# Ranking edges two tiles at a time, attention moved into the degree stage, and load, normalisation and edge keys in one block

### What does this kernel compute?

```python
xn = _layernorm(x, axis=-1)                                  # x: 6250 x 256
x = x + gnn(xn, edges) + mix(xn[None])[0]
x = x + ffn(_layernorm(x, axis=-1)[None])[0]
# inside gnn: (row, col) are the edges and one loop per node
deg = segment_sum(ones_like(row), row);  dinv = rsqrt(deg);  norm = dinv[row] * dinv[col]
out = segment_sum((x @ W)[col] * norm[:, None], row) + b     # three times, with relu
# inside mix: 4 heads of 32
k = softmax(keys, over the nodes)
context = einsum('bhld,bhle->bhde', k, v);  out = einsum('bhde,bhld->bhle', context, q)
```

### Which lines change?

`load` takes in `norm` and the computation of the edge keys, and x comes in four transfers with a semaphore each. The key of an edge is now twice its source tile less its parity, so one ACT pair per two tiles gives a mask that holds 1 for an edge of the first tile, 1024 for one of the second and 0 elsewhere; one scan counts both at once, and the last column of the scan gives both totals, so there is no separate counting pass. Starts of groups are not known during the scan: per five pairs small operations make them from the totals, POOL writes them as scaled identity matrices ("diagonals", four per pair, two limbs for two tiles), and PE multiplies them with the masks and adds all pairs up in PSUM; at the end the starts are added to the packed counts. Attention's projection and sum move from the second ranking pass into the degree steps of `place`, with the projection of a pair issued one pair ahead; ACT gives 4 of its 22 loop columns per step to DVE. The diff, cut to its core:

```diff
-LOOP = 64
-BY_ACT = 22
+LOOP, NO_TILE = 64, 56
+BY_ACT = 18
...
-            sp.dma_start(k.acc[:, 0:TILES - 1, 0:D],
-                         a["x"][0:(TILES - 1) * P, :].rearrange("(t p) d -> p t d", p=P)).then_inc(s_x, 16)
             sp.wait_ge(s_pad, 3)
             for edge, name in ((k.edge[7], "src"), (k.edge[8], "dst")):
                 sp.dma_start(edge.bitcast(I32)[0:REST, FULL:FULL + 1], a[name][EP * FULL:EDGES].rearrange("(p c) -> p c", c=1)
                              ).then_inc(s_e, 16)
+            for q in range(XPARTS):
+                at, end = x_part(q)
+                sp.dma_start(k.acc[:, at:end, 0:D], a["x"][at * P:end * P, :].rearrange("(t p) d -> p t d", p=P)
+                             ).then_inc(k.rows_moved[q], 16)
...
+            dve.wait_ge(s_e, 64)
+            link(dve.tensor_scalar(tmp, src, SHIFT, None, ALU.logical_shift_right))
+            link(dve.tensor_copy(hi, tmp))
+            link(dve.tensor_tensor(equal, src, dst, ALU.is_equal))
+            link(dve.scalar_tensor_tensor(out=hi, in0=equal, scalar=float(LOOP), in1=hi, op0=ALU.mult, op1=ALU.add))
+            link(dve.tensor_scalar(tmp, tmp, 1, None, ALU.bitwise_and))
+            link(dve.tensor_copy(equal, tmp))
+            link(dve.scalar_tensor_tensor(out=key, in0=hi, scalar=2.0, in1=equal, op0=ALU.mult, op1=ALU.subtract))
+            link(dve.tensor_scalar(tmp, src, P - 1, None, ALU.bitwise_and))
+            link(dve.tensor_copy(lo, tmp))
+
+            link(dve.tensor_scalar(tmp, dst, 8, None, ALU.logical_shift_left))
+            link(dve.tensor_copy(val, tmp))
+            link(dve.scalar_tensor_tensor(out=val, in0=val, scalar=1.0, in1=lo, op0=ALU.add, op1=ALU.add))
+            link(dve.tensor_copy(packed, val))
+
+            for t in range(TILES):
+                for q in range(XPARTS):
+                    if t == x_part(q)[0]:
+                        dve.wait_ge(k.rows_moved[q], 16)
+                if t == TILES - 1:
+                    dve.wait_ge(s_x, 16)
+                dve.bn_stats(k.stats[:, t, :], k.acc[:, t, 0:D]).then_inc(s_stats, 1)
...
     def project(self, pe, t):
-        if t == 0:
-            pe.wait_ge(self.s_negated, 1)
-            pe.wait_ge(self.s_preset, 5)
-            pe.wait_ge(self.s_kept, TILES)
-        if t >= 2:
-            pe.wait_ge(self.s_split, 2 * (t - 1))
+        if t >= 4:
+            pe.wait_ge(self.s_split, 2 * (t - 3))
...
     def split(self, act, t):
         act.wait_ge(self.s_projected, t + 1)
         if t >= 2:
             act.wait_ge(self.s_summed, t - 1)
-        act.activation(self.exp[s], self.k.bank[4 + s][:, 0:P], ACT.Exp).then_inc(self.s_split, 1)
-        act.activation(self.val[s][:, 0:P], self.k.bank[4 + s][:, P:D], ACT.Copy).then_inc(self.s_split, 1)
+        act.activation(self.exp[s], self.k.bank[t % 4][:, 0:P], ACT.Exp).then_inc(self.s_split, 1)
+        act.activation(self.val[s][:, 0:P], self.k.bank[t % 4][:, P:D], ACT.Copy).then_inc(self.s_split, 1)
...
-    def second_pass(self, pe):
-        self.project(pe, 0)
-        for t in range(TILES):
-            if t < TILES - 1:
-                self.project(pe, t + 1)
-            self.sum(pe, t)
+    def pair(self, i):
+        return range(2 * i, min(2 * i + 2, TILES))
...
 def place(k, a):
         @block.scalar
         def _(act):
             act.activation(placing.numbers, k.iota[:, :], ACT.Copy).then_inc(placing.s_deg, 1)
+            for i in range(PAIRS):
+                placing.loops_by_scalar(act, i)
+                for t in k.context.pair(i):
+                    k.context.split(act, t)
+            placing.root(act)
             act.wait_ge(s_norm, 1)
             for h in range(HID // DH):
                 b = slice(h * DH, (h + 1) * DH)
...
         @block.tensor
         def _(pe):
+            for t in k.context.pair(0):
+                k.context.project(pe, t)
+            for i in range(PAIRS):
+                for t in k.context.pair(i + 1):
+                    k.context.project(pe, t)
+                placing.degree_products(pe, i)
+                for t in k.context.pair(i):
+                    k.context.sum(pe, t)
...
         def _(dve):
-            dve.reciprocal(krec, k.bank[6][:, P:P + 1]).then_inc(s_norm, 1)
-
             for i in range(PAIRS):
                 placing.degree_hots(dve, i)
                 placing.loops_by_vector(dve, i)
             placing.invert(dve)
+            dve.wait_ge(k.context.s_summed, TILES)
+            dve.reciprocal(krec, k.bank[6][:, P:P + 1]).then_inc(s_norm, 1)
...
+            for q in range(PAIRS):
+                if q % GROUP == 0:
+                    pool.wait_ge(s_limb, q // GROUP + 1)
+                if q >= 2:
+                    pool.wait_ge(s_start, q - 1)
+                pool.tensor_tensor(diag[q % 2], k.ident[:, :].rearrange("p (a n) -> p a n", a=1).to_broadcast([P, 4, P]),
+                                   limbs[:, 4 * q:4 * q + 4].rearrange("p (n a) -> p n a", a=1).to_broadcast([P, 4, P]),
+                                   ALU.mult).then_inc(s_diag, 1)
...
+            def count_group(g):
+
+                c, t = slice(GROUP * g, GROUP * (g + 1)), tiles_of(g)
+                link(dve.tensor_copy(fini[:, c], fin[:, c]))
+                link(dve.tensor_scalar(peri[:, t.start:t.stop:2], fini[:, c], RADIX - 1, None, ALU.bitwise_and))
+                link(dve.tensor_scalar(peri[:, t.start + 1:t.stop:2], fini[:, c], 10, None, ALU.logical_shift_right))
+                dve.tensor_copy(per[:, t], peri[:, t]).then_inc(s_per, 1)
+
+            def start_group(g):
+
+                t = tiles_of(g)
+                dve.wait_ge(s_tot, g + 1)
+                link(dve.tensor_scalar(needi[:, t], k.bank[7][:, 16:16 + 2 * GROUP], GRP * P - 1.0, None, ALU.add))
+                link(dve.tensor_scalar(needi[:, t], needi[:, t], SHIFT + GRP.bit_length() - 1, None, ALU.logical_shift_right))
+                link(dve.tensor_copy(groups[:, t], needi[:, t]))
+                link(dve.tensor_tensor_scan(ends[:, t], groups[:, t], zrow[:, 0:2 * GROUP],
+                                            ends[:, t.start - 1:t.start] if g else 0.0, ALU.add, ALU.add))
+                link(dve.tensor_tensor(start[:, t], ends[:, t], groups[:, t], ALU.subtract))
+                link(dve.scalar_tensor_tensor(out=start[:, t], in0=start[:, t], scalar=float(GRP * P), in1=k.bank[7][:, 0:2 * GROUP],
+                                              op0=ALU.mult, op1=ALU.add))
+                link(dve.tensor_copy(starti[:, t], start[:, t]))
+                link(dve.tensor_scalar(needi[:, t], starti[:, t], LOW - 1, None, ALU.bitwise_and))
+                link(dve.tensor_scalar(starti[:, t], starti[:, t], 11, None, ALU.logical_shift_right))
+                link(dve.tensor_copy(limbs[:, 2 * t.start:2 * t.stop:2], needi[:, t]))
+                dve.tensor_scalar(limbs[:, 2 * t.start + 1:2 * t.stop:2], starti[:, t], -float(BIAS), float(LOW), ALU.add, ALU.mult
...
+            for q in range(PAIRS):
+                s = q % 2
+                dve.wait_ge(s_mask, q + 1)
+                if q >= 2:
+                    dve.wait_ge(s_pos, 2 * (q - 1))
+                dve.tensor_tensor_scan(count[s], mask[q % 10], zeros, 0.0, ALU.add, ALU.add).then_inc(s_count, 1)
+                dve.wait_ge(s_count, q + 1)
+                if q >= 1:
+                    dve.wait_ge(s_pos, 2 * q)
+                dve.copy_predicated(packs, mask[q % 10].bitcast(U16), count[s]).then_inc(s_pos, 1)
+                dve.tensor_copy(fin[:, q:q + 1], count[s][:, EC - 1:EC]).then_inc(s_pos, 1)
+                if q % 2 == 0 and q >= 4:
+                    context.reduce(dve, (q - 4) // 2)
+                if q % GROUP == 0 and q > 0:
+                    start_group(q // GROUP - 1)
+                if q % GROUP == GROUP - 1:
+                    dve.wait_ge(s_pos, 2 * (q + 1))
+                    count_group(q // GROUP)
+            for q in range(11, context.BLOCKS):
+                context.reduce(dve, q)
             context.maximum(dve)
...
+            start_group(PAIRS // GROUP - 1)
...
+            dve.wait_ge(s_start, PAIRS)
+            for i, (at, end) in enumerate(((0, cut), (cut, EC))):
+                link(dve.tensor_tensor(count[0][:, at:end], k.bank[i][:, 0:end - at], away[0][:, at:end], ALU.add))
+                link(dve.scalar_tensor_tensor(out=count[1][:, at:end], in0=k.bank[2 + i][:, 0:end - at], scalar=1.0 / RADIX,
+                                              in1=away[1][:, at:end], op0=ALU.mult, op1=ALU.add))
             dve.wait_ge(context.s_preset, 1)
-            for b in range(TILES):
...
-            dve.wait_ge(s_pos, TILES)
+            link(dve.copy_predicated(pos, first, count[0]))
+            link(dve.copy_predicated(pos, second, count[1]))
...
+            def distance(q):
+                s = q % 2
+                if q >= 2:
+                    act.wait_ge(s_mask, q - 1)
```

(86 more changed lines are left out.)

179 lines of the change are left out of this document (70 added, 109 removed).

### What does the profiler show before the change?

One profiled execution on the slowest core, in us unless ns is written; L12 is line 12 of the kernel. 1 busy time (PEld: TensorE's weight loads), 2 busy tenths in 40 slices (PEclk: granted clock), 3 DMA queues, 4 the chain that ended last, 5 costly groups with the idle time before them and its releaser, 6 DMA issues. The chain is left out here.

```text
span 4567.7 us, 75262 instructions
## 1 busy us (share of the span) xinstructions
PE 3729.1 (82%) x12439; PEld 1913.5 (42%) x12440; DVE 2817.2 (62%) x5303; ACT 2185.2 (48%) x5907; POOL 2937.3 (64%) x3081
## 2 busy tenths in 40 slices
PE   2653699787778878789999999889999989779993
PEld 1433344344444444333333333333443343346662
DVE  6999888644444444466666666566666666554444
ACT  1567799644444454344444444345455445322231
POOL 0027777577777777577777777577777777544441
PEclk9665799889999999999999999999999999879997
DMA  2000100244444444477777777677777787621115
GB/s 82 1 1 1 57 0 0 78 125 131 133 131 129 132 133 129 133 218 221 222 224 221 221 222 220 179 215 222 221 220 223 222 256 221 185 73 61 60 60 188
DMA packets 274192, 658.93 MB, mean 144 GB/s; under 512 B 62107, under 2 KB 116314, under 8 KB 274108
## 3 DMA queue, kind: packets, MB, share of 16 engines
q0 software_dynamic: 191264, 556.55, 41.6%
q1 hardware_dynamic: 72048, 90.33, 5.8%
q10 hardware_dynamic: 10796, 11.14, 0.7%
HBM read 592.93 MB, written 65.78 MB: 144 GB/s over the span
## 5 line engine op out<-in xcount | busy, mean ns | idle before, releaser
L1242 POOL DMA_INDIRECT sb_work<-feats,sb_index x2424 | 2305.5, 951 | 817.2 <-issue 670.8
L1328 PE MATMUL bank<-sb_work 128*128 128x512 f32 (+1 forms) x4848 | 2080.7, 552 | 279.7 <-DMA sb_work<-feats,sb_index 238.3
L1267 DVE TENSOR_TENSOR sb_acc<-sb_acc,bank 128x512 f32 (+1 forms) x2424 | 1448.6, 598 | 1079.0 <-PE bank L1328 722.8
L1328 PEld LDWEIGHTS bank<-sb_work 128*128 128x128 f32 x4848 | 853.2, 196 | 1316.6 <-DVE sb_acc L1267 613.4
L1375 ACT ACTIVATE sb_work<-sb_iota,sb_slot_row 128x128 f32<-128x128 f32 x2424 | 770.0, 388 | 261.7 <-PE bank L1328 253.3
L1359 ACT ACTIVATE sb_index<-sb_slot_dst 128x8 int32 (+1 forms) x306 | 61.1, 202 | 1062.7 <-PE bank L1328 1052.7
L789 POOL DMA_INDIRECT slots<-sb_work x410 | 398.5, 972 | 130.0 <-issue 121.9
L1062 PE MATMUL bank<-sb_wts,sb_stage 128*128 128x512 f32 (+1 forms) x1176 | 450.9, 527 | 2.2 <-ACT sb_stage L1031 2.2
L1378 ACT ACTIVATE sb_work<-sb_work,sb_ones 128x512 f32<-128x512 f32 x606 | 437.4, 722 | 19.7
L758 PE MATMUL bank<-sb_work 128*128 128x440 f16 x1700 | 330.3, 351 | 33.6 <-DVE sb_work L725 20.0
L1062 PEld LDWEIGHTS bank<-sb_wts,sb_stage 128*128 128x128 f32 x1176 | 226.7, 193 | 202.0 <-issue 187.8
(11 more groups left out here) (267 smaller groups left out, 3202.6 us busy)
## 6 DMA issues: line engine op xcount, KB each, us to landing
sb_work<-feats,sb_index POOLq DMA_INDIRECT x2424, 3.6
feats<-sb_acc SPq DMA_DIRECT2D x98, 256.0 KB, 3.5
sb_work<-results SPq DMA_DIRECT2D x6, 1792.0 KB, 16.8
slots<-sb_work POOLq DMA_INDIRECT x410
feats<-sb_acc SPq DMA_DIRECT2D x1, 6272.0 KB, 22.1
resid<-sb_mixing SPq DMA_DIRECT2D x49, 128.0 KB, 2.1
sb_stage<-resid SPq DMA_DIRECT2D x49, 128.0 KB
y_rows<-sb_wts SPq DMA_DIRECT2D x49, 128.0 KB
```

Of the source, the lines that this page charges most:

```text
L1242: pool.indirect_dma_start(out=self.ring[:, s, 0:self.width], out_offset=None, in_=k.feats[self.layer][:, :], in_offset=bass.IndirectOffset ...
L1267: dve.tensor_tensor(k.acc[:, bass.ds(t, 1), 0:self.width], k.acc[:, bass.ds(t, 1), 0:self.width], k.bank[j % self.BANKS][:, 0:self.width]. ...
L1328: pe.matmul(k.bank[j % self.BANKS][:, 0:self.width], self.hot[:, j, :], self.ring[:, j, 0:self.width], start=True, stop=True).then_inc(sel ...
```

### What were the times without the change?

| what | before |
|---|---|
| time, median of 3 runs (lowest to highest) | 4569.55 us (4566.81 to 4571.29) |
| time of the profiled execution | 4569.48 us |
| its span in the trace | 4567.7 us |
| mean granted clock of TensorE, as a share of full speed | 0.928 |
| busy over the span: PE, DVE, ACT, POOL | 82%, 62%, 48%, 64% |
| loading and layer norm | 0 to 67.7 us |
| ranking | 67.7 to 305.4 us |
| degrees, until the counts are inverted | 305.4 to 492.4 us |
| scaling of x, placing by products | 492.4 to 856.4 us |

### What did the forecast say?

DVE was taken to set the pace almost alone ahead of aggregation, so savings there move the rest forward whole. 12 plus 82 less 13 is 81 us off: 4489 us, 8 in 10 between 4462 and 4526.

### What happened to the run time?

Run time went down by 1.4%.

The kernel after takes 4504.9 us (median of 4, 4501.89 to 4508.26), the kernel before 4568.34 us in the runs beside it (4566.81 to 4571.29): the ratio is 0.986, 95% interval 0.9848 to 0.9872. It is faster by 63 us. The profiled execution took 4501.89 us, its span is 4500.2 us, and the mean granted clock of TensorE is 0.947 (before 0.928).

The account below looks back on a forecast made before the run.

Parts of the forecast that it names:

- Loading and norm: Load stage: only the last quarter's statistics, about 4 us, follow x's landing; about 12 us less, 55 instead of 67.7.
- Ranking: Ranking stage: counting pass goes, 25 scans and copies instead of 49; from 238 to about 155 us, 82 less.
- the terms that it names: Ranking on DVE: scans and copies 83 us, small operations 18, position arithmetic 34, waiting for last diagonals 5, key maxima 10.
- Degrees: Degree steps: PE, given projections and sums, needs about 8 us a step and may set the pace; 200 us, 13 more.
- unless its clock rises: Degree steps: exception to PE setting the pace, if denser work raises its clock; no size or chance given.
- only to shift: After the degrees: product stage and POOL's scatter only shift, the scatter still ending first; no change in time counted.
- The forecast's way to a slower kernel: Degree steps: projections and sums in series add 125 us, ranking loses 50 to diagonals; about 4650 us, slower 0.03.

### Why was the prediction right, and where its terms were off?

The forecast was 4489 us with 4462 to 4526 us as its range; 4504.9 us were measured. The gain is real and lies where it was looked for, but it is 63 us instead of 81. Three terms were mis-sized: the ranking gained 9 us less than forecast, the degrees cost 12 us less, and 17 us were lost behind them, where nothing had been forecast. That the error of the degrees makes up for half of the other two is luck.

The main cause of the gain is the ranking of two tiles per scan. The ranking stage became 72.8 us shorter (237.8 to 165.0), of 84.1 us gained before the first gather; 7.6 of the 72.8 are the edge keys, ten operations on DVE that moved into the wait for x, and some 65 are the pairing: 49 counting operations of 1.08 us gone, 25 scans and copies instead of 49, less the small operations that it adds. That the rest of the change does not do it was tried: with attention's move and ACT's 18 columns alone on the kernel before, the time was 4577.87 us beside 4577.13 us (ratio 1.0001, 0.9992 to 1.0011). The pairing was not run without attention's move, so its share is read from the two traces.

Loading and norm: the forecast took 12 us, since only the last quarter's statistics would follow the last landing of x. It was 12.3 us. With the statistics made to wait for all of x, the kernel after started its ranking 12.7 us later, so the overlap is what gains it. Right in mechanism and size.

Ranking: 82 us were forecast (to 155 us; the terms that it names, 83, 18, 34, 5 and 10 us, add up to 150), 72.8 measured. The mechanism was right; what was missing in the sum is that the new products on POOL slow DVE. A predicated copy took 1.74 us beside a product and 1.10 us without, casts 1.31 instead of 0.60 us. With the diagonals made by ACT instead, the ranking took 149.2 us, so the products cost some 16 us, more than the forecast missed by; without them the stage would have been 6 us under the forecast's 155. Of the 16 us, 13.5 are DVE's own operations (busy 134.5 us of the stage with products on POOL, 121.0 without), the copies 7.1 of them (34.7 less 27.6) and the scans 3.0 (50.3 less 47.3). The other 2 to 3 us are waits, no more than two traces of the same ranking differ by (165.0 and 162.4).

That it is the products was tried in a second way: with 25 products added to the kernel before, ten operations on DVE grew from 0.60 and 1.03 to 1.31 and 1.75 us, while the counting operations kept their 1.08 us; with 25 fills in their place the operations with two inputs kept their 1.03 us and casts took 0.87. The page "SBUF — State Buffer" of the Trainium skill, section "Who interferes with whom", says that an operation of VectorE with two inputs in SBUF contends with a GpSimd operation that reads SBUF and not with one that only writes it, and that casts and the tensor-scalar form without an accumulator can contend by their two-port mode. The traces agree: 1.03 to 1.75 us beside products, 1.03 us beside fills, and 1.08 us throughout for the form with an accumulator. When POOL's work in the kernel after was doubled by half-size products, the copies' mean stayed (1.400 us instead of 1.387) and the ranking grew by 3.5 us. The single copies show why: one that starts beside a product of 128x512 takes 1.75 us, beside one of 128x256 1.32 us, and a second product that begins during a copy adds nothing. So what a copy lost here went by the product that was running when it started, not by how much POOL did in all.

Degrees: the forecast added 13 us, because PE, with projections and sums beside the degree products, might need 8 us a step and set the pace. They grew by 0.6 us. The step that failed is the price of PE's work, taken at the granted clocks of before, 0.57 in the degrees and 0.64 to 0.68 in the ranking. In the kernel after PE was granted 0.84 to 0.90 in the degrees; its work came to some 5.2 us a step (70% of 7.42), the 34 degree products to 1.69 instead of 2.94 us, and a step stayed at 7.42 us of DVE. The forecast read the step as DVE waiting for PE, but DVE had set the pace before too: it waited for PE for 2.2 us in 24 steps. That wait is gone, but ACT, with 18 columns instead of 22, also hands over sooner (4.18 instead of 5.09 us), and the two were not tried apart. The forecast had named this case ("unless its clock rises") and then not priced it in. The kernel before with attention moved and ACT's 18 columns shows the same: 0.83 in the degrees, 187.6 us. Why PE had only 0.64 to 0.68 in the ranking with the same attention work, busy 76 to 78% of the time, no run shows.

What lies behind the degrees was "only to shift". On balance it lost 17 us, 18.7 between the first and the last gather (3095.2 to 3113.9) less 2 at the end, and this is the largest error of the sum. The gathers are issued back to back by POOL, one every 1.250 us before and 1.258 us after, and 8 ns in each of 2,424 make 19 us. With 25 products added on POOL and nothing else changed, the kernel before became 25.6 us longer, a ratio of 1.0056 (1.0039 to 1.0072): 7 us in the ranking, and a stretch of 3121.4 us, where a kernel without products on the same chip had 3104.3. With 25 fills instead of the products the time was that of the kernel before (1.0007, 0.9998 to 1.0017), the stretch 3101.5 us. So products on POOL make its later gathers slower, and the same number of fills does not; by what means is open. With the diagonals taken from POOL to ACT, the kernel after went from 0.986 to 0.9794 (0.9778 to 0.9811) of the kernel before; its trace is 22.4 us shorter than that of after, 15.8 in the ranking and 5.5 in the stretch, 3108.4 us. The step was 1.254 us there, as in the other kernels without products on these chips. Why the stretch is still 4 to 7 us longer than in those is open.

The forecast's way to a slower kernel, attention in series with the chain of ACT, PE and DVE, did not come: PE projects a pair ahead while ACT still makes the loop columns. Nor did PE's diagonals hold up the ranking: the wait for the last of them was 1.3 us, where some 5 were forecast.

### What carries over to other kernels?

Work that is moved to an idle engine has two prices beyond its own time: what it holds up on another engine, here VectorE behind GpSimd, and what it leaves behind for a later stage that the same engine paces. Look at what an engine will set the pace of later before giving it something to do earlier; here ScalarE, whose 31.7 us of scaled copies did not lengthen the wait for masks, was the better host for the diagonals, by 0.7% of the kernel. Price TensorE's added work at both clocks, the one granted before and the one that it may be granted with more to do, and give each a chance; the busy share of a stage did not tell here which it would be.

### What did the runs show of the hardware that was not expected?

- After 25 elementwise products on GpSimd (128x512), each of the 2,424 indirect gathers that it issues hundreds of microseconds later takes a little longer: 959 to 962 ns on the mean in the four kernels that have the products, 951 to 955 ns in the four without, one trace of each. Fills in the same number do not do it (953 ns). GpSimd's 410 scatters, which come after the products and before the gathers, do not divide this way: 985 ns with 25 products added to the kernel before, and 985 with attention moved and no products.
- A product of 128x512 took 1.04 us on GpSimd at the least and 1.77 us on the mean in the ranking. VectorE's predicated copy of 128x835 took 1.75 us when it started beside such a product, 1.32 beside one of half the size, 1.10 beside none; a second product during the copy added nothing.
- In the degrees TensorE was busy 39% of the time at 0.57 of its clock, and with attention's work added 70% at 0.83 to 0.90, so that the same degree products took 1.69 instead of 2.94 us; more work made the stage no longer. In the ranking it was busy 78% and granted 0.64.
